# A gate's first layer moved from TensorE to VectorE, PSUM read by ScalarE, and short TensorE warm-ups in a fused two-layer network

## What was changed

In the first stage the gate's first layer (one row of 512 values times `g0`) is no longer four TensorE matmuls: VectorE forms `g0 * gT` column block by column block, adding up four products in `gprod` (128 x 256), and one TensorE matmul with a matrix of ones sums over the partitions and leaves the same row on all 128 partitions. The rest of the gate then runs on 128 partitions, so the matmul that spread the two weights and its copy are gone. Both reads of `pD` go from VectorE to ScalarE: the expert's stays at step 2 (ahead of gelu), the shared one moves from step 5 to the start of step 6. The mixture (slot 4) moves from step 5 to the end of step 4. In the last two stages warm-ups are added or lengthened, one gelu piece is split in two, one of the four bias groups moves behind the maximum, and GpSimd's preparation of the bias parts moves behind the adapter stage.

```diff
-        row = sb("row", [1, 3 * D])
+        row = sb("row", [P, 3 * D])
+        g1_all, gprod = row[:, 0:2 * D].rearrange("p (j d) -> p j d", j=2), row[:, 2 * D:3 * D]
...
+                def evac(dst, count):
+                    act.wait_ge(dn_done, count)
+                    nc.scalar.activation(dst[:, :, :], pD[:, :, 0:D], ACT.Copy,
+                                         scale=1.0 / (SH * SW)).then_inc(ev_done, 1)
...
+                        if p == LAG and not first:
+                            if not (isinstance(i, int) and i == 1):
+                                act.wait_ge(y_done, i - 1)
+                            evac(E_out, i * NP)
+                        if p == PAIRS + LAG:
+                            if not first:
+                                act.wait_ge(y_done, i)
+                            evac(S_out, i * NP + PAIRS)
...
-                        nc.vector.tensor_copy(gT, pR[:, 0:4]).then_inc(gTc_done, 1)
+                        lk(nc.vector.tensor_copy(gT, pR[:, 0:4]))
+                        lk(nc.vector.tensor_scalar(gprod, g0_sb[:, 0, :], gT[:, 0:1], None, ALU.mult))
+                        for c in range(1, 2 * KD):
+                            step = nc.vector.scalar_tensor_tensor(gprod, g0_sb[:, c, :], gT[:, c:c + 1], gprod,
+                                                                  ALU.mult, ALU.add)
+                            if c < 2 * KD - 1:
+                                lk(step)
+                        step.then_inc(gprod_done, 1)
...
-                        nc.vector.tensor_scalar(w2row, ex2, rs1, None, ALU.mult).then_inc(w_done, 1)
+                        lk(nc.vector.tensor_scalar(wbc, ex2, rs1, None, ALU.mult))
                     if slot == 4:
-                        dve.wait_ge(wb_done, g + 1)
-                        lk(nc.vector.tensor_copy(wbc, pR[:, 0:2]))
...
-                        if p == LAG and not first:
-                            evac(E_out, i * NP)
...
-                        if p == 5 and not first:
-                            gate(4, i - 1, lk)
...
                         if p == PAIRS + 1:
-                            if not first:
-                                dve.wait_ge(y_done, i)
-                            evac(S_out, i * NP + PAIRS)
                             split()
...
+                        if p == 4 and not first:
+                            gate(4, i - 1, lk)
...
                     if step == "hidden":
-                        pe.wait_ge(gTc_done, g + 1)
-                        for c in range(2 * KD):
-                            last = nc.tensor.matmul(pR[0:1, 0:D], gT[:, c:c + 1], g0_sb[:, c, :],
-                                                    start=(c == 0), stop=(c == 2 * KD - 1))
-                        last.then_inc(hg_done, 1)
-                    if step == "weights":
-                        pe.wait_ge(w_done, g + 1)
-                        nc.tensor.matmul(pR[:, 0:2], ones[0:1, :], w2row, start=True, stop=True).then_inc(wb_done, 1)
+                        pe.wait_ge(gprod_done, g + 1)
+                        nc.tensor.matmul(pR[:, 0:D], ones[:, :], gprod, start=True, stop=True).then_inc(hg_done, 1)
...
+                    if b >= NB - 3:
+                        keep_warm(pe, pL[1], 2)
...
+                if step == NB + 2:
+                    keep_warm(pe, pL[1], 4)
...
-        GELU = [(0, 0, 2), (1, 0, 2), (0, 2, 4), (1, 2, 4)] + [(f, 0, 4) for f in range(2, FC - 1)] + [
-            (FC - 1, 0, 2), (FC - 1, 2, 3), (FC - 1, 3, 4)]
+        GELU = [(0, 0, 2), (1, 0, 2), (0, 2, 4), (1, 2, 4)] + [(2, 0, 2), (2, 2, 4)] + [
+            (f, 0, 4) for f in range(3, FC - 1)] + [(FC - 1, 0, 2), (FC - 1, 2, 3), (FC - 1, 3, 4)]
...
-            keep_warm(pe, pL[1], 6)
+            keep_warm(pe, pL[1], 10)
...
-            for n in range(4):
+            for n in range(3):
                 add_bias(halves[0][:, n, :])
+            keep_warm(pe, pL[1], 14)
             pe.wait_ge(g_done, gelu_ready(FC - 1, 4))
             max_everywhere(pe, hmax, pR, ht_rdy, hd_dn)
+            add_bias(halves[0][:, 3, :])
...
+                adapt_pool(pool)
                 bias_parts(pool)
-                adapt_pool(pool)
```

More of the change, by code:

```diff
@@ L117, in build @@
         itC = sb("itC", [1, NB], I32)
-        row = sb("row", [1, 3 * D])
-        g1_row, junk_row = row[0:1, 0:2 * D].rearrange("p (j d) -> p j d", j=2), row[0:1, 2 * D:3 * D]
+        row = sb("row", [P, 3 * D])
+        g1_all, gprod = row[:, 0:2 * D].rearrange("p (j d) -> p j d", j=2), row[:, 2 * D:3 * D]
         tiny = sb("tiny", [P, 64])
         gT = tiny[:, 0:4]
-        logit2, mx1, dl2, ex2 = tiny[0:1, 4:6], tiny[0:1, 6:7], tiny[0:1, 8:10], tiny[0:1, 10:12]
-        sm1, rs1, w2row, ebase = tiny[0:1, 12:13], tiny[0:1, 13:14], tiny[0:1, 14:16], tiny[0:1, 16:18]
+        logit2, mx1, dl2, ex2 = tiny[:, 4:6], tiny[:, 6:7], tiny[:, 8:10], tiny[:, 10:12]
+        sm1, rs1, ebase = tiny[:, 12:13], tiny[:, 13:14], tiny[:, 16:18]
         wbc, rstd, vpe = tiny[:, 18:20], tiny[:, 20:22], tiny[:, 22:24]
@@ L178, in build @@
         ev_done = sem("ev_done")
[L181 to L186, removed]
+        gt_done, hg_done, xnt_done, log_done = (sem(n) for n in (
+            "gt_done", "hg_done", "xnt_done", "log_done"))
+        gprod_done, dlt_done, y_done, bn_done, nrm_done, xnTc_done, lg_done = (sem(n) for n in (
+            "gprod_done", "dlt_done", "y_done", "bn_done", "nrm_done", "xnTc_done", "lg_done"))
         ex_done, res_done, rstd_done, xn_ready, xn_stored = (sem(n) for n in (
@@ L204, in build @@
             early_arrived[n] = sem(f"early_in{n}")
-        DVE_LINKS, POOL_LINKS = 8 + 2, 2
+        DVE_LINKS, POOL_LINKS = 4 + 10, 2
         def conv_piece(u, i):
@@ L339, in _ @@
                 sp.dma_start(g0_sb[:, :, :], g0.rearrange("(c p) d -> p c d", p=P)).then_inc(gate_in, 16)
-                sp.dma_start(g1_row, g1T.rearrange("(a j) d -> a j d", a=1)).then_inc(gate_in, 16)
+                sp.dma_start(g1_all, g1T.rearrange("j d -> (j d)").partition_broadcast(P).rearrange("p (j d) -> p j d", j=2)
+                             ).then_inc(gate_in, 16)
                 sp.dma_start(rw_sb[:, :, :], routerT.rearrange("(k p) e -> p k e", p=P)).then_inc(gate_in, 16)
@@ L447, in _ @@
                     iteration(i)
+                act.wait_ge(y_done, NB - 1)
+                evac(E_out, NB * NP)
                 nc.scalar.activation(tiny[:, 52:53], ones[:, 0:1], ACT.Exp)
@@ L458, in _ @@
                     early(n)
[L460 to L463, removed]
                 def gate(slot, g, lk):
@@ L471, in gate @@
                         for j in range(2):
-                            lk(nc.vector.scalar_tensor_tensor(junk_row, pR[0:1, 0:D], 0.0, g1_row[:, j, :],
+                            lk(nc.vector.scalar_tensor_tensor(gprod, pR[:, 0:D], 0.0, g1_all[:, j, :],
                                                               ALU.max, ALU.mult, accum_out=logit2[:, j:j + 1]))
@@ L569, in _ @@
                     iteration(i)
-                evac(E_out, NB * NP)
                 lk = linker(dve, dve_link, (NB - 1) * DVE_LINKS)
@@ L665, in iteration @@
                         up(i, p)
-                        if p == 5 and not first:
-                            gate("weights", i - 1)
                         if p >= LAG:
@@ L696, in _ @@
                 gate("logits", NB - 2)
-                gate("weights", NB - 1)
                 keep_warm(pe, pG[1], 20)
```

## What the kernel has to compute

```python
# layer 0, first half (8 batches of 256 tokens, D = 256, F = 1024)
share  = (gelu(x @ sWi0) * (x @ sWi1)) @ sWo            # shared weights
expert = (gelu(x @ Wi0[label]) * (x @ Wi1[label])) @ Wo[label]
gate_in = concat([expert[:, 0], share[:, 0]], -1)       # token 0 of each batch, 512 values
w = softmax(relu(gate_in @ g0) @ g1)                    # g0 [512, 256], g1 [256, 2]
y = expert * w[:, 0] + share * w[:, 1]
# layer 0, second half: layer norm, router, top 2 of 8 experts (gathered rows)
# layer 1, first half: adapter per batch, relu, residual, layer norm
# layer 1, second half: quantised layers, scale = max|.| / 127 over the whole tensor
h = gelu((xq @ w1q.T + b1) * s)                         # [2048, 1024]
o = (quant(h) @ w2q.T + b2) * s2                        # quant needs the maximum of all of h
```

## Baseline

| what | us |
|---|---|
| median of 3 runs (638.26 to 641.4) | 638.81 |
| the profiled execution's own time | 641.2 |
| its span | 639.3 |
| first stage, from the start to about | 302 |
| TensorE / VectorE / ScalarE busy from 150 to 213 us | 61.40 / 49.85 / 30.73 of 63 |
| TensorE / VectorE / ScalarE busy from 213 to 278 us | 63.43 / 55.68 / 34.26 of 65 |
| adapter stage, in the chain of waits from about | 549 |
| first matmul for the maximum of x in the chain | 582.73 |
| last second-layer matmul of the chain ends | 629.66 |

### Its profile

One profiled execution on the slowest core, in us unless ns is written; L12 is line 12 of the kernel. 1 busy time (PEld: TensorE's weight loads), 2 busy tenths in 40 slices (PEclk: granted clock), 3 DMA queues, 4 the chain that ended last, 5 costly groups with the idle time before them and its releaser, 6 DMA issues. The chain is left out here.

```text
span 639.3 us, 13074 instructions
## 1 busy us (share of the span) xinstructions
PE 586.3 (92%) x4275; PEld 429.3 (67%) x4276; DVE 429.9 (67%) x750; ACT 282.4 (44%) x412; POOL 166.2 (26%) x252
## 2 busy tenths in 40 slices
PE   7899989999999999999687899899999999896885
PEld 4687878878788888877346466566666665462354
DVE  2976996969698796969557244344444665498893
ACT  4755644645455454535010233233333334186852
POOL 1000121202012120302300355355555553560001
PEclk9999999999999999999977999899999999897958
DMA  7974164444535354451200236511111111710003
GB/s 254 307 233 162 34 203 144 151 162 158 170 86 185 123 197 130 149 180 49 66 1 0 65 89 184 201 57 57 57 57 57 57 58 34 238 34 0 1 1 131
DMA packets 51709, 72.33 MB, mean 113 GB/s; under 512 B 9125, under 2 KB 42277, under 8 KB 51686
## 3 DMA queue, kind: packets, MB, share of 16 engines
q1 hardware_dynamic: 47942, 61.79, 30.0%
q0 software_dynamic: 3744, 10.23, 4.9%
HBM read 60.60 MB, written 11.40 MB: 113 GB/s over the span
## 5 line engine op out<-in xcount | busy, mean ns | idle before, releaser
L597 PE MATMUL psum_half<-xt_area,ffn_area 128*128 (+1 forms) x512 | 139.6, 273 | 3.1 <-DVE ffn_area L552 1.7
L599 PE MATMUL psum_half<-xt_area,ffn_area 128*128 (+1 forms) x512 | 139.5, 273 | 0.0
L598 PE MATMUL psum_half<-xt_area,ffn_area 128*128 (+1 forms) x512 | 139.5, 273 | 0.0
L552 DVE SCALAR_TENSOR_TENSOR ffn_area<-stage,ffn_area 128x1024 f16<-128x1024 f32 x46 | 63.1, 1387 | 25.4 <-ACT ffn_area L435 25.4
L618 PE MATMUL psum_half<-ffn_area,hid_hl 128*128 128x256 f16 x256 | 69.9, 273 | 8.4 <-DVE E_out L462 6.9
L422 ACT ACTIVATE gelu_g<-psum_half 128x512 f32<-128x512 f32 x64 | 38.2, 596 | 86.0 <-PE psum_half L599 86.0
L621 PE MATMUL psum_half<-ffn_area,hid_hl 128*128 128x256 f16 x256 | 69.8, 273 | 0.0
L620 PE MATMUL psum_half<-ffn_area,hid_hl 128*128 128x256 f16 x256 | 69.8, 273 | 0.0
L1083 DVE SCALAR_TENSOR_TENSOR hid<-psum_half,xb_sb,gelu_g 128x512 f32<-128x512 f32 x39 | 29.3, 751 | 47.8 <-PE psum_half L1144 47.7
L530 DVE SCALAR_TENSOR_TENSOR hid<-psum_half,gelu_g 128x512 f32<-128x512 f32 x64 | 44.1, 689 | 24.7 <-ACT gelu_g L422 22.4
L1142 PE MATMUL psum_half<-moe_area,S_out 128*128 x156 | 59.1, 379 | 1.0 <-DVE S_out L1068 1.0
(11 more groups left out here) (228 smaller groups left out, 1149.5 us busy)
## 6 DMA issues: line engine op xcount, KB each, us to landing
stage<-in_Wi SPq DMA_DIRECT2D x16, 1024.0 KB, 4.9
stage<-in_guT SPq DMA_DIRECT2D x8, 1024.0 KB, 4.9
stage<-in_Wo SPq DMA_DIRECT2D x7, 1024.0 KB, 5.9
stage<-in_dnT SPq DMA_DIRECT2D x8, 512.0 KB, 3.5
ffn_area<-moe_rows SPq DMA_DIRECT2D x16, 256.0 KB, 4.0
xb_sb<-in_x SPq DMA_DIRECT2D x8, 256.0 KB, 2.8
residual_rows<-xb_sb SPq DMA_DIRECT2D x8, 256.0 KB, 6.0
xn_rows<-XN SPq DMA_DIRECT2D x8, 256.0 KB, 6.2
```

Of the source, the lines that this page charges most:

```text
L552: nc.vector.scalar_tensor_tensor(flat3(lo), src, scale, flat3(hi), ALU.mult, ALU.subtract).then_inc(conv_lo, 1)
L597: nc.tensor.matmul(o, wh[:, k, f], XTh[:, k, tok], start=(k == 0), stop=False)
L598: nc.tensor.matmul(o, wh[:, k, f], XTl[:, k, tok], start=False, stop=False)
L599: last = nc.tensor.matmul(o, wl[:, k, f], XTh[:, k, tok], start=False, stop=(k == KD - 1))
```

## Forecast, written ahead of the run

TensorE was taken to bound the first stage: 2.1 us over seven iterations saves 14.7, the end about 1.5, so 638.8 - 14.7 - 1.5 = 622.6; with a little for new waits 623.5 us, range 617.5 to 631.

## Measured

The kernel now needs 0.65% more time.

The kernel after takes 641.85 us (median of 20 runs, 635.89 to 648.71), the kernel before 637.74 us (20 runs, 632.94 to 641.63). The ratio is 1.0065, with a 95% interval of 1.004 to 1.0089: the change makes the kernel about 4 us slower. Two runs above 646 us were in a slower state of the chip: they stand in that median and are left out of the ratio. The profiled execution of after took 639.76 us, that of before 641.2, so the two traces lie on the far sides of their medians. I therefore read the repeating iterations of the first stage from them and not the difference of the spans.

A forecast was written before the change was run, and what follows sets the result against it.

The forecast's parts named there:

- TensorE sets the pace: First stage: TensorE, busy 65.00 of 68 us, was taken as the bound, so its work and waits removed there are time.
- The size of the saving: First stage, per iteration: less first-layer matmul work, no weight spreading and no wait for the expert's result, together 2.8 us.
- the matmul that remains: Gate's first layer: one matmul of two passes stays on TensorE, about 0.5 us, so 1.4 of 1.9 us is saved.
- I take 0.7 back: First stage, per iteration: 0.7 us deducted for a matmul wait on the fourth product and ScalarE's Wo wait, leaving 2.1.
- The way to the other side: First stage: TensorE waits for `gprod` and ScalarE delays gelu at step 6, 3.5 us against 2.8, 644 us; slower 0.04.
- The four products: Gate's first layer on VectorE: some 0.4 us each, nearly even over an iteration against two PSUM reads and a copy removed.
- The late part: End of the kernel: maxima start about 0.8 us sooner, transposes and maximum matmuls shorten some 1 us; about 1.5 in all.
- the warm-ups keep the clock at full around the maximum: Late stages: the clock of 0.50 should stay at full, shortening transposes and two maximum matmuls by some 1 us together.

## Afterwards

### Why the prediction was wrong

The forecast was 623.5 us with a range to 631; measured were 641.85 us against 637.74.

The main cause: taking work off TensorE bared a serial chain that was almost as long as TensorE's own iteration. It starts when the load of Wo (the expert's down weights) lands, runs through ScalarE, VectorE and the gate to the mixture, and ends 10.7 us later, when the shared result has left PSUM and TensorE may use its place again. The change didn't shorten it: the mixture was done 8.9 us after the landing instead of 10.0, but the read of the shared result was put in ScalarE's order behind a conversion that waits for VectorE. TensorE then waits 2.0 us an iteration, and after six of seven such waits its granted clock falls to 1.2 GHz for 3.0 to 3.4 us, which costs 1.6 us more. With the read alone moved one place forward in ScalarE's order the kernel took 628.36 us, 0.9862 of before; with the wait filled by eight throw-away matmuls the clock stayed at full and it took 633.67 us, 0.9935. Neither gives TensorE its old work back.

In one iteration, by the time from one read of the shared result to the next; the chain is from the landing of Wo to the shared result being out, the rest from there to the next landing (with an eighth of Wo loaded ScalarE never waits for it, so no landing can be read):

| kernel | iteration, us | chain | rest | ratio to before |
|---|---|---|---|---|
| before | 36.53 | 10.73 | 25.80 | 1 |
| before, one eighth of Wo loaded | 36.52 | | | 0.9992 |
| after, one eighth of Wo loaded | 33.83 | | | 0.9684 |
| after, shared result read in step 5 | 34.87 | 9.50 | 25.38 | 0.9862 |
| after, both reads on VectorE and the mixture at step 5, as before | 35.72 | 10.37 | 25.35 | 0.9933 |
| after, the wait filled | 36.12 | 10.69 | 25.43 | 0.9935 |
| after | 37.74 | 10.70 | 27.04 | 1.0065 |

Where the chain binds and the clock stays up, the rest is 25.4 us in all three kernels, so the chain's length sets the iteration. In the kernel after it is 1.6 us more, the fall of the clock. What fills these 25.4 us was not followed.

- "TensorE sets the pace, so TensorE work and waits removed there are time." This step failed. It was true of the kernel before: loading only an eighth of Wo there changed nothing (36.52 us). But busy 65.00 of 68 us says who is the bound, not how far the next one is behind. In the trace of before the shared result was out at 184.36 us and TensorE wanted its place at 185.2, 0.8 us of slack at that place; over the whole loop it was less, 36.5 us for TensorE against 10.7 + 25.4 = 36.1. With the chain at its old length and the clock at full, an iteration fell by 0.4 us (36.12) and not by 2.8.
- The size of the saving was right: 2.8 us forecast (1.4 for the first layer, 0.4 for the spreading, 1.0 for the wait for the expert's result), 2.7 measured, once the chain was made short by loading an eighth of Wo (33.83 against 36.53). Within it the matmul that remains was put too low: it keeps TensorE busy 4.1 us in six gates, 0.7 a gate and not 0.5.
- "ScalarE waits 2.7 us an iteration for Wo, which a shorter iteration doesn't shrink; I take 0.7 back." The right wait was looked at and its term was mis-sized. What had to be followed is the chain behind that wait, 10.7 us from the landing to the read. By the two kernels with and without the whole Wo it gives back 36.12 - 33.83 = 2.3 us of the 2.7, at a full clock.
- The clock was not in the sum for the first stage. It costs 37.74 - 36.12 = 1.6 us an iteration. 2.3 + 1.6 = 3.9 us against 2.7 saved is the loss of 1.2 us an iteration. The loss stands in the last four of the seven iterations; over the first three the kernel after gains 0.8 us in all. The stage's last read of the expert's result is 4.9 us later, 308.99 against 304.14; the two medians differ by 4.1 us.
- The way to the other side that the prediction gave, 3.5 us an iteration lost against 2.8 saved through ScalarE standing behind the mixture at step 6, names the right place and gave 644 us, near the measured 641.85, at a chance of 0.04. The nearness is partly luck. It had the wrong parts: the fourth product held up nothing (behind it VectorE waited 3.30 us for Wo's conversion in any case), the load of the residual came in time, and what was late was the read itself, not the gelu.
- The four products cost VectorE 0.35 us and three times about 0.5 us a gate, 0.4 was said. Alone they gain: with the reads left on VectorE the kernel took 632.86 us, 0.9933.
- The late part was put at 1.5 us. Alone it gave 637.74 us, 0.9987 with an interval of 0.9956 to 1.0018, so a gain of that size is neither shown nor excluded. That the warm-ups keep the clock at full around the maximum isn't shown either: from 608 to 612 us it is 0.50 before and 1.00 after, but 0.61 with the late changes alone and 0.53 in the kernel after with both reads on VectorE, which has the same warm-ups.

The traces of before and after are 4.5 us apart at the end of the first stage (the last router logits at 320.54 and 325.04) and only 2.2 us apart when the experts' first gather starts (350.92 and 353.14). That is no effect of the change: the kernel before with an eighth of Wo loaded runs the same code between the two, and there it took 26.6 us (318.52 to 345.11) where the kernel before took 30.4. The clock differs between these two, 1.00 and 0.79 from 325 to 345 us. So single traces scatter behind the first stage by about as much as the change costs, and the difference of two spans says nothing on it.

### What to carry to other kernels

Before work is taken off a bound engine, measure how much earlier its inputs and free buffers are ready than it needs them, in every step of one iteration. The smallest of these margins, and not the bound engine's saving, limits the gain: here 0.8 us was to spare at one step, 2.7 were saved on TensorE, and 0.4 to 0.8 came out where the clock stayed up and the read wasn't moved forward. A producer that hands a buffer on shouldn't be queued behind an instruction that waits for something else. And if a wait of some two microseconds opens on TensorE, look at the clock behind it: here the waiting took back 2.3 us an iteration of what was saved and the clock 1.6 more, and filling the wait gave the 1.6 back.

### What the hardware showed that I had not expected

In the kernel after the granted clock fell to 0.50 after five TensorE waits of 2.0 to 2.1 us, in the middle of an iteration in which it was otherwise busy, and stayed there for 3.4 us; it also fell after one of 3.2 us. But one wait of 2.39 us did not bring it down (TensorE's first matmul behind the wait, then two windows of 2 us, where the granted clock is the third figure from the end):

```profile
110.99 0.28 PE L628 MATMUL psum_half<-ffn_area,hid_hl 128*128 128x256 f16 x1 [2.39 <-ACT S_out L417]
```

```profile
110.00:112.00 2.00, 1.01 (x10) 0.91 (x11) 1.59 (x2) 2.00 (x4) 0.48 (x1) 1.00 0.06 20
112.00:114.00 2.00, 2.00 (x21) 1.79 (x19) 2.00 (x4) 0.93 (x2) 0.00 (x0) 1.00 0.03 8
```

Nor did one of 2.13 us, at 73.00 in the kernel after with both reads on VectorE. The length of a wait alone thus doesn't tell whether the clock falls. The waits of the kernel before in the first stage, up to 1.5 us, left it at 1.00. The Trainium skill, page "TensorE: Matmul & The Clock Gate", section "HAM oscillation — how this bites in real kernels", describes matmul loops in which each round's wait for data lowers the clock and the next round starts slow. The trace after agrees, with six such falls in seven iterations, though what is waited for there is not a load itself but ScalarE's read of the shared result.
